# Stacks of queries made in two halves of the tokens, keys split first, in a two-layer transformer kernel

### What is the reference?

```python
h = _layernorm(x, axis=-1) * (1 + ca) + sa
...
qkv = x @ W_qkv_v.T @ W_qkv_u.T
q, k, v = jnp.split(qkv, 3, axis=-1)
...
scores = jnp.einsum('bhtd,bhsd->bhts', q, k) * scale
attn = jax.nn.softmax(scores.astype(jnp.float32), axis=-1).astype(q.dtype)
y = jnp.einsum('bhts,bhsd->bhtd', attn, v)
y = y.transpose(0, 2, 1, 3).reshape(Bq, Tq, C)
y = y @ W_o_v.T @ W_o_u.T
```

### Which lines change?

Queries are projected into bank 7 and keys into bank 1, keys first. The split makes the two low parts of all keys first, then those of the queries for tokens 0 to 255 (`split` 0); those for tokens 256 to 511 are made at unit 4 of the first scores (`split` 1). Each of the eight query stacks is made for tokens 0 to 255 in the setup, and for tokens 256 to 511 in a new item `queries_more`, put at units 20, 22, 24, 30, 32, 38, 40 and 48, through bank 7. The units from 32 on wait for these halves; the order of bank 7 now includes them. The stacks of keys stay whole; in the setup each pair's keys come ahead of its queries.

```diff
--- before.py
+++ after.py
@@ -45,6 +45,7 @@
 SA, CA, GA, SB_, CB, GB = range(6)
 
 S2_FROM = 16
+QUERIES_AT = [20, 22, 24, 30, 32, 38, 40, 48]
 QUANT_STEPS, SIZED_STEPS = 9, 7
 EARLY_QUANT, FIRST_QUANT = 4, 6
 HALF_STEP = 2.0 ** 22
@@ -59,7 +60,7 @@
 
 
 
-SETUP = [("stack", n) for n in range(2 * NPAIR)]
+SETUP = [(kind, j) for j in range(NPAIR) for kind in ("keys", "queries")]
 SETUP[4:4] = [("mod0_rows", 0)]
 SETUP += [("wout", 0), ("mod1_cols", 0), ("mod1_rows", 0)]
 
@@ -128,6 +129,10 @@
             order.append(("maxima", u // 8 - 1))
         if u % 8 == 2 and u > 8:
             order.append(("maxima_turn", u // 8 - 1))
+        if u == 4:
+            order.append(("split", 1))
+        if u in QUERIES_AT:
+            order.append(("queries_more", QUERIES_AT.index(u)))
         if u >= S2_FROM:
             second(2)
     order += [("s1_max", units - 2), ("s1_max", units - 1), ("maxima", ROUNDS - 1)]
@@ -141,7 +146,7 @@
 
 
 ORDER0 = attention0_order()
-BANK7 = [item for item in ORDER0 if item[0] in ("maxima_turn", "group")]
+BANK7 = [item for item in ORDER0 if item[0] in ("maxima_turn", "group", "queries_more")]
 
 
 FEED = ["out0_turn", "gate_up", "out0", "gate_up", "out0_add", "hidden", "prep", "norm_f", "hidden", "prep", "prep", "prep", "quant_h", "scale_f", "prep",
@@ -256,7 +261,7 @@
 SEMAPHORES = """
     sel_clear l0_clear pad_clear x_in c_in wu0_in wv0_in wo0_in mod0_in rows0_in l1q_in ffn_in mod1_in l1v_in moe_in ident_ready consts pool_step sel_ready
     silu_ready wuT_ps wuT_ready fold_ps wqkv_ready cols0_ps g0_ready
-    cols_q var_q rstd_q xn_q hT_ps_q hT_q qk_ps prep_ps prep_ev v0_ps hi_ready split_ready v0_ready
+    cols_q var_q rstd_q xn_q hT_ps_q hT_q qk_ps prep_ps prep_ev v0_ps hi_ready split_ready v0_ready qm_ps qm_ready
     set_ps set_ev late_ps late_ev s1_ps s1_red nm_ready nmT_ps nmT_ready s2_ps exp_done pv_done ot_ready oT_ps y_ready
     wq_ready wd_ready yT_ps yT_ready at_ps
     var_f rstd_f hq_ready hqT_ps hqT_ready gu_ps sg_ready hh_ready hv_ready hs_ready hq2_ready hdT_ps hdT_ready dn_ps dn_added
@@ -382,10 +387,11 @@
 
         SETUP_BANKS = [bank[3], bank[4], bank[5]]
         LATE_BANKS = [bank[1], bank[2]]
+        SPLIT_BANKS = [bank[7], bank[1]]
         ROUND_BANKS = {2: bank[3], 3: bank[4]}
         FFN_BANKS = ((1, 2, 6), (3, 4, 7), (1, 2, 7), (3, 4, 7))
         PREP_BANKS = [bank[5], bank[0]]
-        STACKED = [SETUP.index(("stack", n)) + 1 for n in range(2 * NPAIR)]
+        STACKED = [SETUP.index(("queries", j)) + 1 for j in range(NPAIR)]
 
         @block.sync
         def _(sp):
@@ -572,18 +578,18 @@
                 nc.scalar.activation(hTq, bank[7][:, :], ACT.Identity, scale=cols0[:, 1:2], bias=cols0[:, 0:1]).then_inc(S["hT_q"], 1)
 
             def qkv(k):
-                for s in range(2):
-                    act.wait_ge(S["qk_ps"], s + 1)
-                    nc.scalar.copy(parts[:, 3 * s, :], bank[s][:, :]).then_inc(S["hi_ready"], 1)
+                for at, s in enumerate((1, 0)):
+                    act.wait_ge(S["qk_ps"], at + 1)
+                    nc.scalar.copy(parts[:, 3 * s, :], SPLIT_BANKS[s][:, :]).then_inc(S["hi_ready"], 1)
 
             def setup(n):
                 act.wait_ge(S["set_ps"], n + 1)
                 src = SETUP_BANKS[n % 3]
                 kind, k = SETUP[n]
-                if kind == "stack" and k % 2 == 0:
-                    ins = nc.scalar.copy(QS[:, k // 2, :], src[:, :])
-                elif kind == "stack":
-                    ins = nc.scalar.activation(KS[:, k // 2, :], src[:, :], ACT.Identity, bias=ones_rows[:, :])
+                if kind == "queries":
+                    ins = nc.scalar.copy(QS[:, k, 0:TH], src[:, 0:TH])
+                elif kind == "keys":
+                    ins = nc.scalar.activation(KS[:, k, :], src[:, :], ACT.Identity, bias=ones_rows[:, :])
                 elif kind == "mod0_rows":
                     ins = nc.scalar.copy(rows0[:, :, :].rearrange("p k c -> p (k c)"), src[:, :])
                 elif kind == "wout":
@@ -608,6 +614,10 @@
                 else:
                     ins = nc.scalar.copy((wqf, wkf)[k // 2][:, 512 * (k % 2):512 * (k % 2) + 512], src[:, :])
                 ins.then_inc(S["prep_ev"], 1)
+
+            def queries_more(j):
+                act.wait_ge(S["qm_ps"], j + 1)
+                nc.scalar.copy(QS[:, j, TH:T], bank[7][:, 0:TH]).then_inc(S["qm_ready"], 1)
 
             def maxima_turn(g):
                 if g >= 2:
@@ -725,7 +735,7 @@
                 act.wait_ge(S["hv_ready"], i + 1)
                 nc.scalar.activation(quant_h_scratch[1], ROUND_BANKS[i][:, 0:I0] if i >= 2 else quant_h_scratch[0], ACT.Abs, scale=HALF_STEP).then_inc(S["hs_ready"], 1)
 
-            own = dict(
+            own = dict(queries_more=queries_more, 
                 size_h=size_h,
                 load=load, silu_c=silu_c, turn_wu=turn_wu, fold_qkv=fold_qkv, modulate_q=modulate_q, qkv=qkv, setup=setup, v0=v0, prep=prep,
                 maxima_turn=maxima_turn, warm_exp=warm_exp, s2=s2, pv_out=pv_out, out0_turn=out0_turn, turn_x=turn_x, gate_up=gate_up, turn_h=turn_h,
@@ -891,13 +901,13 @@
 
             def split(k):
 
-                for s in range(2):
-                    dve.wait_ge(S["hi_ready"], s + 1)
-                    step(nc.vector.tensor_tensor(resid, bank[s][:, :], parts[:, 3 * s, :], ALU.subtract))
-                    step(nc.vector.tensor_copy(parts[:, 3 * s + 1, :], resid))
-                    nc.vector.tensor_tensor(parts[:, 3 * s + 2, :], resid, parts[:, 3 * s + 1, :],
+                for n, s, t in (((0, 1, slice(0, T)), (1, 0, slice(0, TH))), ((2, 0, slice(TH, T)),))[k]:
+                    dve.wait_ge(S["hi_ready"], min(n + 1, 2))
+                    step(nc.vector.tensor_tensor(resid[:, t], SPLIT_BANKS[s][:, t], parts[:, 3 * s, t], ALU.subtract))
+                    step(nc.vector.tensor_copy(parts[:, 3 * s + 1, t], resid[:, t]))
+                    nc.vector.tensor_tensor(parts[:, 3 * s + 2, t], resid[:, t], parts[:, 3 * s + 1, t],
                                             ALU.subtract).then_inc(S["split_ready"], 1)
-                    dve.wait_ge(S["split_ready"], s + 1)
+                    dve.wait_ge(S["split_ready"], n + 1)
 
             def s1_max(u):
                 h, i = 2 * (u // 4 % NPAIR) + u % 2, NT // 2 * (u // (2 * H0)) + u // 2 % 2
@@ -1161,8 +1171,8 @@
             def qkv(k):
                 pe.wait_ge(S["wqkv_ready"], 1)
                 pe.wait_ge(S["hT_q"], 1)
-                for s in range(2):
-                    mm(bank[s][:, :], wqkvT[:, s * C:(s + 1) * C], hTq).then_inc(S["qk_ps"], 1)
+                for s in (1, 0):
+                    mm(SPLIT_BANKS[s][:, :], wqkvT[:, s * C:(s + 1) * C], hTq).then_inc(S["qk_ps"], 1)
                 for i in range(NT):
                     ins = mm(bank[6][:, i * C:(i + 1) * C], hTq[:, i * P:(i + 1) * P], wqkvT[:, 2 * C:3 * C])
                 ins.then_inc(S["v0_ps"], 1)
@@ -1172,15 +1182,11 @@
                     pe.wait_ge(S["set_ev"], n - 2)
                 dst = SETUP_BANKS[n % 3]
                 kind, k = SETUP[n]
-                if kind == "stack":
-
-                    s, j = k % 2, k // 2
-                    if k < 2:
+                if kind in ("keys", "queries"):
+                    if k == 0:
                         pe.wait_ge(S["sel_ready"], 1)
-                        pe.wait_ge(S["split_ready"], k + 1)
-                    for part in range(3):
-                        ins = mm(dst[:, :], sel[:, s, part, 2 * j:2 * j + 2].rearrange("p b c -> p (b c)"), parts[:, 3 * s + part, :],
-                                 part == 0, part == 2)
+                        pe.wait_ge(S["split_ready"], 1 if kind == "keys" else 2)
+                    ins = stacked(dst, 1, k, slice(0, T)) if kind == "keys" else stacked(dst, 0, k, slice(0, TH))
                 elif kind == "mod0_rows":
                     pe.wait_ge(S["rows0_in"], 16)
                     ins = mod_rows(dst, 0, GA, 4)
@@ -1196,6 +1202,18 @@
                     mod_rows(dst[:, 0:C], 1, GA, 1)
                     ins = mod_rows(dst[:, C:2 * C], 1, GB, 1)
                 ins.then_inc(S["set_ps"], 1)
+
+            def stacked(dst, s, j, t):
+                for part in range(3):
+                    ins = mm(dst[:, 0:t.stop - t.start], sel[:, s, part, 2 * j:2 * j + 2].rearrange("p b c -> p (b c)"), parts[:, 3 * s + part, t],
+                             part == 0, part == 2)
+                return ins
+
+            def queries_more(j):
+                if j == 0:
+                    pe.wait_ge(S["split_ready"], 3)
+                bank7_free(("queries_more", j))
+                stacked(bank[7], 0, j, slice(TH, T)).then_inc(S["qm_ps"], 1)
 
             def mod_rows(dst, l, j, n):
 
@@ -1245,7 +1263,9 @@
                 h, i = 2 * (u // 4 % NPAIR) + u % 2, NT // 2 * (u // (2 * H0)) + u // 2 % 2
                 j = h // 2
                 if u % 4 == 0 and u < 2 * H0:
```

(10 more changed lines are left out.)

### Where does the old version spend its time?

The page is one execution under the profiler, slowest core; times in us unless marked ns, Lnnn a source line. Parts: engine busy times, 40 slices in busy tenths (PEclk is TensorE's granted clock), DMA queues, the critical chain, the costliest instruction groups (busy, mean ns, idle before and its releaser), DMA issues.

```text
span 264.2 us, 5559 instructions; the slowest of 8 cores (261.9 to 264.2 us)
## 1 busy us (share of the span) xinstructions
PE 228.2 (86%) x2103; PEld 159.0 (60%) x2103; DVE 206.5 (78%) x484; ACT 145.3 (55%) x304; POOL 105.1 (40%) x105
## 2 busy tenths in 40 slices
PE   1779979888879778828999999999998999999992
PEld 0433343343334465406668778877987888889992
DVE  7786856999998498789999899978895766396553
ACT  2436746888878564994655665455432542622220
POOL 6713354000001111189999999978781001000000
PEclk9999977999999999995999999999999999999998
DMA  5889930000000000000000000000000000000000
GB/s 123 232 151 236 286 106 1 4 1 3 1 3 0 2 2 0 1 0 2 0 0 2 0 4 2 2 0 4 2 2 0 2 2 1 0 2 20 0 0 22
DMA packets 9961, 8.10 MB, mean 31 GB/s; under 512 B 3600, under 2 KB 8784, under 8 KB 9936
## 3 DMA queue, kind: packets, MB, share of 16 engines
q1 hardware_dynamic: 9504, 7.74, 11.7%
q10 hardware_dynamic: 432, 0.02, 0.1%
HBM read 7.46 MB, written 0.26 MB: 29 GB/s over the span
## 4 chain that ended last, share of the span: by engine, by line
PE 67%; DVE 9%; ACT 8%; POOL 7%; issue 3%; DMA 3%; SPq 1%; ACTq 0%; DVEq 0%
PE bank L1129 59%; PE bank L1374 4%; POOL left L540 3%; POOL left L544 2%; DMA left<-in_L_attn_W_o_u 1%; PE bank L1298 1%; ACT right L628 1%; POOL left L528 1%; POOL left L533 1%; DMA right<-NMT 1%; SPq L427 1%; DVE NM L905 1%; ACT L621 1%; ACT NMT L616 1%; DVE acc L1108 1%
## 5 line engine op out<-in xcount | busy, mean ns | idle before, releaser
L1129 PE MATMUL bank<-right 128*32 128x256 f32 (+3 forms) x496 | 53.2, 369 | 7.6 <-DMA right<-NMT 2.4
L905 DVE TENSOR_REDUCE NM<-bank 128x1 f32<-128x512 f32 x64 | 40.7, 684 | 9.5 <-PE bank L1129 9.5
L1129 PEld LDWEIGHTS bank<-right 128*32 128x32 f32 (+2 forms) x496 | 20.2, 104 | 37.0 <-issue 11.4
L628 ACT ACTIVATE right<-bank 128x512 f32<-128x512 f32 x64 | 34.5, 595 | 10.2 <-PE bank L1129 10.0
L540 POOL TENSOR_TENSOR left<-left,frec 128x1024 f32<-128x1024 f32 x16 | 30.4, 1902 | 1.1 <-DVE frec L1010 1.1
L1129 PE MATMUL bank<-right,w 128*128 128x256 f32 x128 | 30.6, 382 | 0.3 <-DVE right L1095 0.3
L722 ACT ACTIVATE right<-bank 128x256 f32<-128x256 f32 x32 | 12.2, 383 | 26.5 <-PE bank L1129 21.7
L1095 DVE TENSOR_TENSOR right<-right,bank 128x256 f32<-128x256 f32 x32 | 13.3, 420 | 15.3 <-ACT right L722 15.1
L1129 PEld LDWEIGHTS bank<-right,w 128*128 128x128 f32 x128 | 23.1, 191 | 3.2 <-DVE right L1095 0.7
L681 ACT ACTIVATE left<-left 128x1024 f32<-128x1024 f32 (+1 forms) x16 | 16.0, 1000 | 13.9 <-POOL left L533 13.9
L1033 DVE RECIPROCAL left<-left 128x128 f32<-128x128 f32 x16 | 15.0, 938 | 10.5 <-ACT left L704 10.5
(11 more groups left out here) (229 smaller groups left out, 428.7 us busy)
## 6 DMA issues: line engine op xcount, KB each, us to landing
w<-in_L_ffn_W SPq DMA_DIRECT2D x2, 1024.0 KB, 11.1
left<-in_L_attn_Wq SPq DMA_DIRECT2D x1, 512.0 KB, 5.9
left<-in_L_attn_Wk SPq DMA_DIRECT2D x1, 512.0 KB, 6.5
wv<-in_L_attn_Wv SPq DMA_DIRECT2D x1, 512.0 KB, 5.9
wo<-in_L_attn_Wo SPq DMA_DIRECT2D x8, 64.0 KB, 5.5
right<-NMT SPq DMA_DIRECT2D x32, 1.0 KB
left<-in_L_wmod SPq DMA_DIRECT2D x1, 384.0 KB, 8.2
xin<-in_L_attn_x SPq DMA_DIRECT2D x1, 256.0 KB, 3.4
```

Source lines behind the costliest of these rows:

```text
L628: nc.scalar.activation(PT[:, 2 * (q % 2):2 * (q % 2) + 2, x, :], bank[3 + p % 3][:, :].rearrange("p (c t) -> p c t", c=2), ACT.Exp, scale= ...
L905: nc.vector.tensor_reduce(NM[:, i, h:h + 1], bank[u % 3][:, :], AX.X, ALU.max, negate=True).then_inc(S["s1_red"], 1)
L1129: return nc.tensor.matmul(o, l, r, start=start, stop=stop)
```

### What were the times without the change?

| what | value |
|---|---|
| time, median of 3 runs | 266.6 us (265.52 to 267.25) |
| profiled execution, its own time | 266.29 us |
| its span on the slowest core | 264.2 us (cores 261.9 to 264.2) |
| busy: TensorE, VectorE, ScalarE, GpSimd | 228.2, 206.5, 145.3, 105.1 us |
| TensorE on the chain that ended last | 67% |

### What was predicted before the run?

The prediction took the kernel as bound in turn by the chain making the stacks, one transfer and TensorE. Sum: 266.6 - 1.2 (earlier transfers) + 2.1 (postponed halves) - 0.3 (half clock ending earlier) = 267.2 us, range 264.8 to 269.2.

### What happened to the run time?

Run time went up by 0.79%.

The changed kernel takes 268.49 us (median of 11 runs; before, on the same chip, 265.72): 1.0079 times the time before, 95% interval 1.0052 to 1.0107. One of the eleven runs took 294.03 us, with four cores at a lower granted clock, and the ratio leaves it out. Its profiled execution took 267.22 us, with spans of 260.9 to 265.3 us by core. From the last division of the first attention to the end nothing moved on the slowest core: 264.2 - 88.8 = 175.4 us before, 265.3 - 89.9 = 175.4 after. All of the difference arises ahead of it.

What follows compares the result with a forecast made beforehand.

Steps and rivals of the forecast that it cites:

- Scores 1.5 us earlier, first maxima turned 2.6 us earlier: Ahead of the rounds: shorter second split and halved query stacks start scores some 1.5 us earlier, first maxima turn about 2.6.
- The transfers stay behind the loads: Maxima rows before the second scores: issued at 29, still queued behind bulk loads, landing near 36.3 instead of 37.6; 1.2 us arrive.
- 4 us without work: TensorE ahead of the second scores: idles about 4 us instead of 1.72, then again starts the rounds at half clock.
- Halves at the half clock 0.6 us each, those in steady rounds 0.15: Postponed query halves in the rounds: two at half clock about 0.6 us each, six others about 0.15 each; 2.1 us.
- TensorE's price of a half: Each postponed query half in the rounds: an estimated 0.33 us of TensorE, less what falls into waits for VectorE.
- The half clock would end a little earlier: Start of the rounds: the half clock may end earlier, taking 0.3 us off the time.
- The rival: Maxima rows slip through the loads, all 2.6 us arrive, halves cost only 1.1: 265.1 us; no separate chance given.

### Why was the prediction right, and where a step missed?

The change makes the query stacks of the first attention in two halves; the forecast was 267.2 us (+0.6), within 264.8 to 269.2, and most likely within 1%. Measured: 268.49, a ratio of 1.0079 (1.0052 to 1.0107).

**The main cause.** What the change saves ahead of the rounds is used only in part, because the second scores are released by four small transfers that stand behind 3 MB of expert weights in the same queue: the second turn of the maxima (turn 1, a round after turn 0) comes 1.5 us earlier on the slowest core (37.17 for 38.67) against 2.7 on core 3 (34.39 for 37.12), which didn't wait. The eight postponed halves are paid in rounds that TensorE nearly fills, with 2.54 us on the slowest core, the part at the half clock included; and more cores run at the half clock. The number that shows it: with those loads moved behind the last transfer of this kind, in both kernels, the change costs nothing measurable (0.9936 against 0.9956 of the time before, overlapping intervals), instead of +0.8%. And with the loads where they were but the postponed halves made in the wait, just ahead of the second scores, the time is 0.9993 of before (0.9958 to 1.0029).

**Scores 1.5 us earlier, first maxima turned 2.6 us earlier: right in kind, 0.5 too large for the maxima.** The split of half the queries took 1.2 us instead of 1.9, its matmuls 0.49 instead of 0.81; scores started at 18.81 instead of 20.11, and the first turn of the maxima 2.07 us earlier instead of 2.6.

**The transfers stay behind the loads: right, its time in part by luck.** The forecast had them land near 36.3, so that 1.2 us arrive (its two times, 37.6 and 36.3, give 1.3); the second scores started at 36.20 (before: 37.71), 1.51 us earlier. The 36.3 was assumed and not worked out: on the seven cores of the changed kernel that waited, the second scores started between 34.37 and 36.22. Its 4 us without work ahead of them were 2.93. With the loads moved behind the last rows of maxima, rows issued at the same time (29.8) released them at 33.57. The Trainium skill, DMA: Bandwidth & Descriptors, section Queues, rings and completion order, says that SyncE and ScalarE each own one row of rings and that on each transfer engine descriptors are consumed in ring order; those two start times are what this would give. But the rows don't simply arrive with the end of the loads: issued 1.98 us earlier (29.74 for 31.72), they released the scores 1.51 us earlier, after 6.5 us instead of 6.0. Even issuing them took longer: the first of the four occupied SyncE's queue for 1.99 us behind the loads, and for 0.75 with the loads moved. Whether their place in the queue or the busy transfer engines hold them isn't separated, as no run sent the rows through another queue. How long the loads last differs by core: on core 3 the share of the transfer engines fell to 0.24 at 32 to 33 us and it never waited, while core 0 still showed 0.37 at 35 to 36.

**Halves at the half clock 0.6 us each, those in steady rounds 0.15: the second of these is the term that was mis-sized.** The forecast took TensorE's price of a half as 0.33 us, of which waits for VectorE would swallow some. It is 0.43: the weight loads around two halves (changed kernel, core 0) show it, 48.78 to 49.21 and 49.95 to 50.38.

```profile
48.78 0.22 PEld L1139 LDWEIGHTS bank<-right 128*128 128x128 bf16 x3 [0.23 <-issue]
49.21 0.22 PEld L1139 LDWEIGHTS bank<-right 64*128 64x128 bf16 x5 [0.21 <-issue]
...
49.95 0.22 PEld L1139 LDWEIGHTS bank<-right 128*128 128x128 bf16 x3 [0.23 <-ACT right L620]
50.38 0.12 PEld L1139 LDWEIGHTS bank<-right 64*128 64x128 bf16 x4 [0.21 <-issue]
```

A steady round has one wait of 0.35 us for VectorE. Two halves hide it once: 2 x 0.43 - 0.35 = 0.51, and the round grew from 5.97 to 6.51, by 0.54. The last half stands alone in a round, at a place with no wait, and costs 0.47. The five halves in steady rounds cost 0.54 + 0.54 + 0.47 = 1.55 us instead of the 0.75 forecast. The three halves of the first round, most of it at the half clock, cost 0.98 us on the slowest core, where the forecast's prices (two at 0.6, one at 0.15) make 1.35. With all halves made in the wait, the round is 5.97 again.

**The half clock would end a little earlier (0.3 us off): this brought nothing.** On the slowest core it ended 1 us earlier (the granted clock was back at 1.00 from 43 instead of 44 us, with 0.83 in the microsecond ahead of that in both), but the second scores started 1.51 us earlier, so that more of their work ran at half. And it came to more cores: of the profiled executions, seven of eight cores after and four before (1, 2, 4 and 7) fell to 0.50 at the start of the rounds. On core 3, at full clock in both kernels, three halves cost the first round nothing (6.83 for 6.85 us from turn 1 to turn 2); on the slowest cores the same stretch grew from 7.44 to 8.42 us. Filling the wait with twelve unread matmuls kept all eight cores at 1.00 and cut it to 6.96. The Trainium skill, TensorE: Matmul & The Clock Gate, section What's actually happening, has a gate with two states, 1.2 and 2.4 GHz, and puts the lower one down to an idle array; the filled wait agrees. But in the kernel before, core 1 fell without a wait and core 7 after one of 0.22 us, and with the loads moved three cores of the changed kernel fell to half with no idle stretch over 0.3 us ahead of the second scores, so the measurements show that the wait isn't the only way there. What else brings it isn't shown here.

**The ledger of the slowest cores** (before against after, profiled executions): up to the first turn -2.07 us; from there to turn 1, with the held transfer, +0.57; first round with three halves, at the half clock in both, +0.98; the three next rounds +1.56; the rest +0.06: +1.1 us in sum. The forecast's sum was -1.2 + 2.1 - 0.3 = +0.6; the same terms measured are -1.5, +2.54 and nothing, so its errors in front, in the halves and in the clock partly cancel. The medians differ by more, 2.8 us (the ratio makes 2.1 of it). That the half clock reached more cores would explain it, as the slowest core sets the time. What speaks for it: over the changed kernel's ten other runs the slowest core averages 266.2 us and 65% of all cores show a mean granted clock below 0.975, while the kernel before, in 30 runs on another occasion, has 264.2 us and 25%. How much of the 2.8 us this makes isn't measured. The rival, all of the gain in front arriving because the rows slip through the loads, is what core 3 shows, where the loads had ended: 1.3 us ahead after the first attention. It didn't set the time.

### What carries over to other kernels?

Before shortening a chain, look at what releases the work behind it: a small transfer issued behind bulk loads in the same queue took up to 6.5 us here where it took at most 3.8 without them, and those loads' data is first used at 213 us. The first remedy is to issue such loads later: that alone was worth 0.4% in the kernel before, and 1.4% in the changed one (0.9936 for 1.0079). Work taken off a prologue isn't free where it lands: price it by the time between issues around it (0.43 us here, not the estimated 0.33), and put it into a stretch where its engine idles rather than into rounds that it fills. On eight cores ask for each term on how many of them it holds; a gain on the undisturbed ones doesn't count.

### What did the runs show of the hardware that was not expected?

The eight cores finish the same loads at different times: in one execution the transfer share was 0.24 at 32 to 33 us on core 3 and 1.08 on core 0, so the same wait is 2.93 us on one core and absent on another. A transfer is also held up in its issue: the first of the four rows kept SyncE's queue busy for 1.99 us behind the loads and for 0.76 on the core whose loads had ended sooner.

TensorE can fall to the half clock without a visible wait. In the changed kernel with late expert loads, core 0 was busy 2.00 of 2.00 us in each of 28 to 30 and 30 to 32 us, 1.00 of 1.00 at 32 to 33 and 0.78 at 33 to 34, and its granted clock stood at 0.62 in the next microsecond and 0.50 after it; core 1, with 0.75 at 33 to 34, stayed at 1.00. A clock episode there costs 0.2 to 1.5 us in one round (7.15 to 8.42 on seven cores against 6.96 with the same items at full clock).
